# One plane product of a convolution split into three float32r products, with its terms formed by accumulating transfers

### Which function is being tuned?

```python
for idx in range(L):                                   # L = 8, x is (32, 128, 28, 28)
    x = relu(conv3x3(x, conv_w[idx], padding='SAME') + conv_b[idx])
    ht, ct = _dsu(x.mean((-2, -1)), ht, ct)            # two small linear layers, sigmoid, tanh
    if idx != 0:
        k = k * _dsu(k, hx, cx)[0]                     # hx, cx: the state of image 0
        v = v * _dsu(v.mean((-2, -1)), hx, cx)[0][..., None, None]
        w = softmax(einsum('bc,btc->bt', x.mean((-2, -1)), k) / sqrt(128))
        x = x + einsum('bt,btchw->bchw', w, v)
    k, v = append(k, q), append(v, x)
return x
```

### What was edited?

Of the two end planes, the odd one (`m == 3`) is split like the middle ones: `round_end` on ScalarE writes its rounded part `end_hi` and the negated plane into `end_lo`, GpSimd issues a transfer that adds the plane to `end_lo` (`add_end`), and TensorE makes three float32r products instead of one float32 product. The weights for it are split when they are prepared, so that a task's end weights are 9 planes of 128 x 128 in place of 6, in a ring of 2. In the 217 tasks of later layers of images 1 to 31, the end terms are no longer subtracted on VectorE: ScalarE writes the negated history (`negate`), and a transfer issued by GpSimd adds the neighbours (`add_neighbours`). TensorE takes the full end product (`odd_end`, for the odd output columns) before the split one (`even_end`). VectorE takes the maximum of the scores after the first step of `attend` in a slot, ScalarE and GpSimd take their steps in another order, and `HIST` goes from 39 to 36 rows, with 9 in place of 7 of them lent to the weight preparation.

```diff
-HIST = 39
-SCRATCH_ROWS = 7
+HIST = 36
+SCRATCH_ROWS = 9
...
-SLOT_US = 7.5
-W_RING = 3
+SLOT_US = 7.0
+W_RING = 2
...
+        self.direct = self.late or layer == 0
...
-        end_weight = [sb(f"end_weight{b}", [128, 6, 128]) for b in range(W_RING)]
-        end_weights = nc.dram_tensor("end_weights", (L, 128, 6 * 128), f32, kind="Internal").ap()
+        end_weight = [sb(f"end_weight{b}", [128, 9, 128]) for b in range(W_RING)]
+        end_weights = nc.dram_tensor("end_weights", (L, 128, 9 * 128), f32, kind="Internal").ap()
...
+        end_hi = [sb(f"end_hi{b}", [128, PLANE], f32r) for b in range(2)]
+        end_lo = [sb(f"end_lo{b}", [128, PLANE], f32r) for b in range(2)]
...
+        def direct_till(t):
+
+            return sum(u.direct for u in TASKS[:t.number + 1])
+
+        def added_till(t):
+
+            return t.number + 1 - direct_till(t)
+
...
-                sp.wait_ge(w_gathered, 3 * (l + 1))
-                sp.dma_start(end_weights[l], staged[:, l % 2].rearrange("p k o -> p (k o)")).then_inc(
+                sp.wait_ge(w_ready, 3 * (l + 1))
+                sp.dma_start(end_weights[l], staged[:, l % 2, 3:12].rearrange("p k o -> p (k o)")).then_inc(
...
-                if n is not None and n % 3 == 2:
-                    store_weights(n // 3)
-                if AT.get(slot + 2):
-                    stream(AT[slot + 2])
+                m = round_in(slot - 2)
+                if m is not None and m % 3 == 2:
+                    store_weights(m // 3)
+                if AT.get(slot + 1):
+                    stream(AT[slot + 1])
...
                 if m < 2:
                     hi, lo = mid_hi[t.n % 2], mid_lo[t.n % 2]
                     pairs = ((w_hi[l], hi), (w_lo[l], hi), (w_hi[l], lo))
+                elif m == 3:
+                    w, hi, lo = end_weight[t.n % W_RING][:, :, :].bitcast(f32r), end_hi[t.n % 2], end_lo[t.n % 2]
+                    pairs = ((w[:, 3:6], hi), (w[:, 6:9], hi), (w[:, 3:6], lo))
                 else:
                     pairs = ((end_weight[t.n % W_RING], end_terms[t.n % DEPTH]),)
-                for row in rows:
+                parts = [(row, k) for row in rows for k in range(len(pairs))]
+                for row, k in sorted(parts, key=lambda p: p[1]) if m == 3 else parts:
+                    w, terms = pairs[k]
+                    if m == 3 and k == 2 and row == rows[0]:
+                        pe.wait_ge(end_rested, 16 * (t.number + 1))
                     o0, o1 = max(0, 1 - row), H - max(0, row - 1)
-                    for k, (w, terms) in enumerate(pairs):
-                        mm = nc.tensor.matmul(
-                            bank[:, o0 * HALF:o1 * HALF], w[:, 3 * (m % 2) + row, :],
-                            terms[:, m % 2, (o0 + row - 1) * HALF:(o1 + row - 1) * HALF],
-                            start=fresh and row == 1 and k == 0, stop=row == 2 and k == len(pairs) - 1,
-                            skip_group_check=True)
+                    mm = nc.tensor.matmul(
+                        bank[:, o0 * HALF:o1 * HALF], w[:, (3 * m if m < 2 else 0) + row, :],
+                        (terms if m == 3 else terms[:, m % 2])[:, (o0 + row - 1) * HALF:(o1 + row - 1) * HALF],
+                        start=fresh and row == 1 and k == 0, stop=row == 2 and k == len(pairs) - 1,
+                        skip_group_check=True)
                 return mm
...
-            def even_end(t):
-                pe.wait_ge(end_formed, t.number + 1)
+            def odd_end(t):
+                some(pe, end_formed, direct_till(t))
                 pe.wait_ge(edges_formed, t.number + 1)
                 pe.wait_ge(seeded, t.number + 1)
                 pe.wait_ge(w_streamed[t.n % W_RING], 16 * sum(u.n % W_RING == t.n % W_RING for u in TASKS[:t.number + 1]))
-                product(t, 3, sum_bank(t))
-
-            def odd_end(t):
-                product(t, 2, diff_bank(t)).then_inc(conv_done, 1)
+                product(t, 2, diff_bank(t))
+
+            def even_end(t):
+                pe.wait_ge(end_rounded, t.number + 1)
+                product(t, 3, sum_bank(t)).then_inc(conv_done, 1)
 
...
                 if prev is not None:
+                    odd_end(prev)
                     even_end(prev)
-                if prev is not None:
-                    odd_end(prev)
...
             def round_weights(n):
                 l, r = n // 3, n % 3
                 act.wait_ge(w_formed, n + 1)
+                nc.scalar.activation(staged[:, l % 2, 6 + r].bitcast(f32r), staged[:, l % 2, r], ACT.Copy)
                 nc.scalar.activation(w_hi[l][:, r:6:3, :], halves[:, n % 2], ACT.Copy).then_inc(w_rounded, 1)
...
+            def negate(t):
+
+                some(act, conv_done, done_by(t.n - DEPTH))
+                wait_older(t)
+                nc.scalar.activation(end_terms[t.n % DEPTH][:, :, :], planes(history(t.older)), ACT.Copy,
+                                     scale=-1.0).then_inc(end_negated, 1)
+
             def form_edges(t):
+
                 some(act, conv_done, done_by(t.n - DEPTH))
                 edge = view(end_terms[t.n % DEPTH][:, :, :], HALF - 1, [[PLANE - HALF + 1, 2], [HALF, H]])
                 if t.layer:
-                    if t.layer > 1:
-                        act.wait_ge(attended, t.older.attending + 1)
-                    else:
-                        act.wait_ge(relu_done, t.older.number + 1)
+                    wait_older(t)
+                    if not t.direct:
+                        act.wait_ge(end_summed, 16 * added_till(t))
                     src = view(history(t.older), HALF - 1, [[PLANE - HALF + 1, 2], [HALF, H]])
                 else:
                     wait_x(act, t)
                     src = view(x_of(t)[:, :], W - 2, [[3 - W, 2], [W, H]])
                 nc.scalar.activation(edge, src, ACT.Copy, scale=-1.0).then_inc(edges_formed, 1)
+
+            def round_end(t):
+
+                some(act, conv_done, done_by(t.n - 2))
+                some(act, end_formed, direct_till(t))
+                act.wait_ge(edges_formed, t.number + 1)
+                terms = end_terms[t.n % DEPTH][:, 1, :]
+                nc.scalar.activation(end_hi[t.n % 2][:, :], terms, ACT.Copy)
+                nc.scalar.activation(end_lo[t.n % 2][:, :], terms, ACT.Copy, scale=-1.0).then_inc(end_rounded, 1)
 
...
                 if quad:
                     joint_relu(quad)
+                if near is not None and not near.direct:
+                    negate(near)
                 if behind and behind.layer and slot > SCRATCH_FREE:
                     exponentials(behind)
...
                 if near is not None and not near.late:
                     round_middle(near)
+                if cur is not None:
+                    round_end(cur)
                 if round_in(slot - 2) is not None:
...
+                early = attends and slot > SCRATCH_FREE
                 if behind3 and behind3.layer:
-                    attend(behind3, behind3.head, behind3.layer)
+                    attend(behind3, behind3.head, min(behind3.head + 1, behind3.layer))
+                if early:
+                    maximum(behind)
+                if behind3 and behind3.layer:
+                    attend(behind3, behind3.head + 1, behind3.layer)
                 if lead4 and lead4.layer:
                     make_factors(lead4)
                     attend(lead4, 0, lead4.layer)
                 if near is not None and near.late:
                     form_middle(near)
-                if attends:
+                if attends and not early:
                     maximum(behind)
-                if near is not None:
+                if near is not None and near.direct:
                     form_end(near)
                 if attends:
                     make_factors(behind)
...
-            def rests(t):
+            def gated(t):
 
                 behind = follower(t.n - 1, 2)
                 if behind and behind.layer and not t.late:
                     pool.wait_ge(link, behind.links + 2)
-                rest(t, 0, first_rest)
-                rest(t, 1, second_rest)
+
+            def add_neighbours(t):
+
+                pool.wait_ge(end_negated, added_till(t))
+                some(pool, end_summed, 16 * added_till(t) - 16)
+                nc.gpsimd.dma_start(
+                    view(end_terms[t.n % DEPTH][:, :, :], 0, [[PLANE + 1, 2], [1, PLANE - 1]]),
+                    view(history(t.older), 1, [[PLANE - 1, 2], [1, PLANE - 1]]),
+                    accum_op=ALU.add).then_inc(end_summed, 16)
+
+            def add_end(t):
+
+                pool.wait_ge(end_rounded, t.number + 1)
+                some(pool, end_rested, 16 * t.number)
+                nc.gpsimd.dma_start(end_lo[t.n % 2][:, :], end_terms[t.n % DEPTH][:, 1, :],
+                                    accum_op=ALU.add).then_inc(end_rested, 16)
 
             def step(slot):
                 quad, lead, lead3 = QUADS.get(slot), leader(slot, 2), leader(slot, 3)
```

(47 more changed lines are left out.)

### Where does the old version spend its time?

How to read it: one execution, slowest core, us unless ns; L and a number is a source line. 1 busy time by engine, 2 the same in 40 slices (tenths; PEclk the granted TensorE clock), 3 DMA queues, 4 the chain that set the end, 5 groups by cost and what they waited for, 6 DMA issues and landing times.

```text
span 2109.9 us, 30621 instructions
## 1 busy us (share of the span) xinstructions
PE 2004.3 (95%) x9179; PEld 1542.6 (73%) x9179; DVE 1741.1 (83%) x3131; ACT 941.4 (45%) x2987; POOL 724.9 (34%) x1298
## 2 busy tenths in 40 slices
PE   8998988889999999999999999999999999999985
PEld 7776766667777777777777777777777777777764
DVE  5566677997789888889988888898888877789998
ACT  4444443334444444454444444444444444444432
POOL 2333333323323333333333333333333333333322
PEclk9999999999999999999999999999999999999998
DMA  5221111122122121122221122222211222111111
GB/s 168 91 83 53 46 46 38 43 78 68 53 68 69 46 84 61 61 69 68 69 68 61 59 64 68 68 69 68 68 61 61 68 76 61 53 54 61 46 53 39
DMA packets 49556, 136.33 MB, mean 65 GB/s; under 512 B 6314, under 2 KB 6388, under 8 KB 49396
## 3 DMA queue, kind: packets, MB, share of 16 engines
q1 hardware_dynamic: 49396, 134.38, 20.4%
HBM read 118.37 MB, written 15.99 MB: 64 GB/s over the span
## 4 chain that ended last, share of the span: by engine, by line
PE 67%; DVE 22%; issue 5%; POOL 4%; ACT 2%; DMA 0%; DVEq 0%; ACTq 0%; POOLq 0%; SPq 0%
PE banks L551 64%; DVE hist_all L1014 10%; DVE banks L1014 4%; DVE banks L947 2%; DVE end_terms L974 2%; DVE mid_terms L967 1%; PE banks L656 1%; DVE mid_terms L968 1%; POOL mid_lo L1141 1%; PE banks L601 1%; POOL state L1132 1%; POOL state L1134 1%; DVE factors L997 1%; PE banks L644 1%; POOL factor L1126 0%
## 5 line engine op out<-in xcount | busy, mean ns | idle before, releaser
L551 PE MATMUL banks<-end_terms,end_weight 128*128 128x378 f32 (+1 forms) x3072 | 1048.1, 491 | 8.2 <-DVE banks L947 8.2
L1141 POOL TENSOR_TENSOR mid_lo<-mid_terms,mid_hi 128x392 fp32r<-128x392 f32 x512 | 540.2, 1076 | 947.9 <-ACT mid_hi L749 901.0
L551 PEld LDWEIGHTS banks<-end_terms,end_weight 128*128 128x128 f32 x3072 | 578.6, 192 | 356.2 <-issue 21.0
L551 PE MATMUL banks<-mid_hi,w_hi 128*128 128x378 f32 (+1 forms) x1536 | 622.7, 405 | 64.3 <-POOL mid_lo L1141 31.2
L551 PE MATMUL banks<-mid_lo,w_hi 128*128 128x378 f32 (+1 forms) x1536 | 523.9, 341 | 0.0
L551 PE MATMUL banks<-mid_hi,w_lo 128*128 128x378 f32 (+1 forms) x1536 | 523.8, 341 | 0.0
L551 PEld LDWEIGHTS banks<-mid_hi,w_hi 128*128 128x128 f32 x1536 | 294.4, 192 | 117.6 <-issue 35.6
L1014 DVE SCALAR_TENSOR_TENSOR hist_all<-hist_all,factors 128x784 f32<-128x784 f32 x349 | 371.2, 1063 | 7.3
L846 ACT ACTIVATE banks<-banks,conv_bias 128x784 f32<-128x784 f32 x217 | 192.3, 886 | 370.4 <-PE banks L551 370.4
L947 DVE TENSOR_TENSOR banks<-first_product,banks 128x392 f32<-128x392 f32 x256 | 145.2, 567 | 245.9 <-PE banks L551 242.0
L1014 DVE SCALAR_TENSOR_TENSOR banks<-hist_all,factors,banks 128x784 f32<-128x784 f32 x330 | 342.2, 1037 | 6.2
(11 more groups left out here) (88 smaller groups left out, 1268.4 us busy)
## 6 DMA issues: line engine op xcount, KB each, us to landing
end_weight<-end_weights SPq DMA_DIRECT2D x256, 384.0 KB, 3.0
x_in<-in_x SPq DMA_DIRECT2D x32, 392.0 KB, 3.5
out<-hist_all SPq DMA_DIRECT2D x32, 392.0 KB, 4.0
hist_all<-in_L_conv_conv_w SPq DMA_DIRECT2D x8, 576.0 KB, 4.3
end_weights<-hist_all SPq DMA_DIRECT2D x8, 384.0 KB, 4.4
hist_all<-in_L_conv_ih_w SPq DMA_DIRECT2D x1, 48.0 KB
hist_all<-in_L_conv_hh_w SPq DMA_DIRECT2D x1, 48.0 KB
hist_all<-in_L_conv_conv_b SPq DMA_DIRECT2D x1, 4.0 KB
```

The lines of the kernel that those rows point to most:

```text
L551: mm = nc.tensor.matmul(bank[:, o0 * HALF:o1 * HALF], w[:, 3 * (m % 2) + row, :], terms[:, m % 2, (o0 + row - 1) * HALF:(o1 + row - 1) * H ...
L1141: nc.gpsimd.tensor_tensor(mid_lo[t.n % 2][:, m, :], mid_terms[t.n % 2][:, m, :], mid_hi[t.n % 2][:, m, :].bitcast(f32), ALU.subtract).then ...
```

### What were the times without the change?

| | |
|---|---|
| time, median of three | 2112.11 us (2110.93 to 2113.91) |
| profiled execution | 2111.69 us, span 2109.9 us |
| TensorE busy | 2004.3 us, 95% of the span |
| VectorE busy | 1741.1 us, 83% |
| ScalarE busy | 941.4 us, 45% |
| GpSimd busy | 724.9 us, 34% |
| shares of the chain that ended last | TensorE 67%, VectorE 22%, issue 5%, GpSimd 4%, ScalarE 2% |

### What happened to the run time?

The kernel now needs 1.8% more time.

The kernel after takes 2149.11 us (median, 2145.64 to 2153.18) against 2111.99 us before: a ratio of 1.0175, with a 95% interval of 1.0153 to 1.0198. It is slower by 37 us where 75 us less were forecast. The profiled execution took 2153.18 us, with a span of 2151.3 us.

A forecast was written before the change was run, and what follows sets the result against it. The prediction took TensorE to bound the kernel where the change acts. From 2112 us it took 97 us for shorter products and added back 20 to 25 us, giving 2037 us, range 2000 to 2105.

The forecast's parts named there:

- Nine split matmuls in place of six float32 ones, 97 us: TensorE's odd end plane: 1.97 us of products become 1.59, 0.38 us less a task, 97 us over 256 tasks.
- Two accumulating transfers, each with most of a slot: GpSimd issues two transfers a task, for which no row has a price; each has most of a 7 us slot.
- take back 20 to 25 us for rows and queues: About 25 us lost: three fewer history rows, TensorE's early idling, and more waits in ScalarE's and GpSimd's in-order queues.
- VectorE loses 199 us: VectorE drops the 0.915 us subtraction of end terms in 217 of the 256 tasks, 199 us.
- ScalarE gains 435 us and stays under TensorE: ScalarE's negated copies (184 us) and plane copies (251 us) add to 941 us; about 0.72 of the steady stretch.
- The named way to the slower side: A task's serial path through both transfers overruns its slots by 0.8 us: 205 us more, about 2220 us; slower 0.18.

### Why was the prediction wrong?

**The main cause.** The kernel after issues two transfers a task from GpSimd: the first adds the neighbours to the negated end planes, the second forms the remainder of the split plane. The scratch set aside for such transfers (`dynamic_dma_scratch_size=1024`) is too small for two. At intervals GpSimd is held at the issue of a first transfer until the second transfer before it has landed: 20 holds of 2.2 to 5.0 us, 66 us in all. With the scratch at 3072 and not one instruction changed, no such hold was left (1.3 us of waits of at most 0.4 us) and the kernel took 2057.0 us in place of 2149.1. That is 92 us, and the whole change from a gain of 54 us to a loss of 37. That the room comes round is inferred, from holds at every 15th transfer of the steady stretch that end 0.3 us after a landing; that its size is the cause, the run shows.

**How the holds become 92 us.** ScalarE waits for the held transfer before it writes the edges (the column that has no neighbour), and everything of the next step stands behind that in its queue, the next negated copy too, for which the next first transfer waits. The round of negated copy (0.84 us), transfer (4.5 us from issue to landing) and edges (0.30 us) takes 5.6 us, against 6.75 us of TensorE's products in a task, so a hold of 2 to 5 us runs over and makes the next round late. ScalarE's waits at the edges were 111.6 us, and 13.0 us with the larger scratch; the waits of TensorE's matmuls for ScalarE's step of the recurrent cell went from 44.5 to 2.5 us. The granted clock of TensorE went with it: over the whole execution 0.963, against 0.980 before and 0.971 with the larger scratch; what of the 92 us that makes is not told apart. When the edges were moved behind the next negated copy, the kernel took 2091.4 us, so the loop passes on 58 us; without the second transfer the same move was worth only 7 us (2043.9 to 2036.8).

**"Nine split matmuls in place of six float32 ones, 97 us": right.** A task's products went from 7.11 us to 6.75 us, 0.36 us and 92 us over 256 tasks. As soon as the holds are gone, a gain shows at the end of the kernel too, 54 us with the larger scratch.

**"Two accumulating transfers, each with most of a slot; take back 20 to 25 us for rows and queues": the step that failed.** The prediction found no row with a price for GpSimd's issuing, and judged the two transfers by their flight alone, with 3.0 us for the nearest row. The flights measured 4.5 and 4.4 us, half as long again, and still within a slot. What it put at nothing is that an issue itself can stand still with nothing to wait for in the program. The change raises the scratch from 256 to 1024, and the prediction has no term for its size. The term for rows and queues should have been 20 us for the rows and 92 us for the holds. The rows alone, put into the kernel before, took it from 2109.6 to 2130.0 us. Without the holds, 2112 - 92 (the products) + 20 is 2040 us; with the larger scratch 2057 us were measured. Of the remaining 17 us, 13 go when a subtraction on GpSimd takes the place of the second transfer and its copy on ScalarE (2043.9 us); they are not taken apart further.

**"VectorE loses 199 us": it lost 46.** Its busy time went from 1741.1 to 1694.9 us. The subtraction is gone, but the sums that form the middle terms went from 310 to 403 us (lines 967 and 968 before, 1017 and 1018 after). In the two timelines such a sum takes 0.56 us with no subtraction of GpSimd beside it, before and after. Beside a subtraction of GpSimd it took 0.95 us on average before (151 of 448 sums) and 1.36 us after (191 of 448). The steps of the attention went from 937 to 961 us; the rest is in smaller groups. With the subtraction put back on VectorE the kernel took 2111.3 us, no better than before, so the relief of VectorE is needed for the gain.

**"ScalarE gains 435 us and stays under TensorE": right in size** (941.4 to 1319.6 us, 378 more), and this load was not what cost the 92 us: with the larger scratch ScalarE is as busy (1320.5 us). Its second copy, added to a kernel without the second transfer, was worth some 5 us.

**The named way to the slower side** was that a task's serial path of negated copy, transfer, edges, rounding and second transfer would not fit its slots, at 0.8 us in every task and 2220 us in all. The path was right, the reason was not: with the larger scratch it fits well enough for 2057.0 us, and what broke it was 20 holds and not a shortage in every task.

The Trainium skill, "DMA: Bandwidth & Descriptors", section "SWDGE vs HWDGE vs iDMA", says that GpSimd computes the descriptors of its transfers itself and puts them in rings kept in on-chip memory. The trace agrees as far as it goes: an issue occupies GpSimd for 1.27 and 0.93 us. That GpSimd is held when the room is short is shown by the run with the larger scratch. The Trainium skill, "SBUF — State Buffer", section "SBUF: two separate sides", has another reason for late descriptors: while VectorE runs an instruction in one of its two-port modes, GpSimd is locked out and cannot write them. That would have left the holds in place when only the scratch grew, and they went.

### What carries over to other kernels?

When transfers move to GpSimd's queue, look at its "issue" waits in front of each transfer: a wait of microseconds with no instruction behind it may be the transfers' scratch running short, as here, and then one constant removes it. Look also at the waits that name an instruction which the program does not wait for there: five of the 20 holds stood under such names. Price a new transfer by its issue and by what stands behind it in each in-order queue, not by its landing alone. A remainder of 392 elements was cheaper as one GpSimd instruction (2043.9 us) than as a copy and a transfer, even with the larger scratch (2057.0 us).

### What was not expected of the hardware?

Three times the scratch did not make a third of the holds but none: 1.3 us of such waits were left of 55.5 us. By what rule the room is given back, the runs do not show. Where one transfer a task is issued, the small scratch held nobody (2.5 us of such waits in all); there the program has each transfer landed before it issues the next.

GpSimd's time is dear well before it is full: one idle instruction a task, about 1 us, took the kernel from 2043.9 to 2154.5 us, with GpSimd busy 1567.9 of 2150.3 us. VectorE's busy time rose with it, from 1648.7 to 1765.8 us, and ScalarE's waits for the first transfer from 23.5 to 137.9 us; which of the two costs the 110 us is not shown.
